# Second attention: the probabilities turned by VectorE blocks and a round trip through DRAM, with the value product one step later

**Profiler page.** How to read it: one execution, slowest core, us unless ns; L and a number is a source line. 1 busy time by engine, 2 the same in 40 slices (tenths; PEclk the granted TensorE clock), 3 DMA queues, 4 the chain that set the end, 5 groups by cost and what they waited for, 6 DMA issues and landing times. The chain is left out here.

```text
span 859.8 us, 13910 instructions
## 1 busy us (share of the span) xinstructions
PE 807.7 (94%) x5156; PEld 651.0 (76%) x5156; DVE 441.8 (51%) x807; ACT 455.9 (53%) x1164; POOL 198.9 (23%) x176
## 2 busy tenths in 40 slices
PE   5899999998599999999999999999999999889997
PEld 3655555554388888888888888888888888767775
DVE  1687788776334443444545444545444335445443
ACT  2376667676344553554464455464454365475553
POOL 3276666663101111110111111111011032200000
PEclk9999999998599999999999999999999999999999
DMA  7312122220200000000000000000000001020001
GB/s 206 75 61 69 55 73 73 73 62 26 84 27 1 1 1 2 1 1 2 1 1 1 1 0 0 0 0 0 1 1 1 1 26 38 25 98 25 1 24 49
DMA packets 27242, 25.47 MB, mean 30 GB/s; under 512 B 10160, under 2 KB 23872, under 8 KB 27200
## 3 DMA queue, kind: packets, MB, share of 16 engines
q1 hardware_dynamic: 27200, 24.90, 9.8%
HBM read 20.70 MB, written 4.19 MB: 29 GB/s over the span
## 5 line engine op out<-in xcount | busy, mean ns | idle before, releaser
L890 ACT ACTIVATE probs<-bank,nm 128x128 f32<-128x128 f32 x256 | 90.5, 366 | 221.0 <-DVE nm L972 221.0
L1028 POOL TENSOR_TENSOR probs<-probs,rinv 128x512 f32<-128x512 f32 x64 | 66.6, 1041 | 433.7 <-DVE rinv L981 433.7
L645 PE MATMUL bank<-x1h,w_hi 128*128 128x512 f32 x256 | 112.8, 441 | 5.0 <-DVE x1l L958 5.0
L645 PE MATMUL bank<-x1h,w_lo 128*128 128x512 f32 x256 | 102.1, 399 | 0.0
L645 PE MATMUL bank<-x1l,w_hi 128*128 128x512 f32 x256 | 102.0, 398 | 0.0
L513 ACT ACTIVATE pt<-ring 128x1024 f32<-128x1024 f32 x64 | 65.8, 1029 | 54.2 <-PE ring L396 52.5
L1002 DVE COPY Vv<-bank 128x512 f32<-128x512 f32 x64 | 44.3, 692 | 82.2 <-PE bank L645 82.2
L593 DVE TENSOR_REDUCE mcol<-ring 128x4 fp32r<-128x1024 f32 x64 | 77.9, 1218 | 6.8 <-PE ring L385 6.7
L645 PE MATMUL bank<-w_hi,x1h 128*128 128x256 f32 x256 | 71.9, 281 | 0.0
L962 DVE COPY pT<-ring 128x512 f32<-128x512 f32 x64 | 44.2, 690 | 53.8 <-PE ring L770 53.6
L645 PE MATMUL bank<-w_hi,x1l 128*128 128x256 f32 x256 | 71.7, 280 | 0.0
(11 more groups left out here) (160 smaller groups left out, 1746.5 us busy)
## 6 DMA issues: line engine op xcount, KB each, us to landing
stage<-in_L_cond_qkv_w_dram SPq DMA_DIRECT2D x12, 512.0 KB, 4.5
mb<-in_cond_dram SPq DMA_DIRECT2D x8, 256.0 KB, 3.9
xs<-in_x_dram SPq DMA_DIRECT2D x8, 256.0 KB, 4.3
stage<-in_L_cond_out_w_dram SPq DMA_DIRECT2D x4, 512.0 KB, 3.5
kept<-X SPq DMA_DIRECT2D x1, 2048.0 KB, 8.0
raw<-in_L_cond_ffn_w_dram SPq DMA_DIRECT2D x8, 256.0 KB, 2.8
xk<-kept SPq DMA_DIRECT2D x1, 2048.0 KB, 8.3
out_dram<-X SPq DMA_DIRECT2D x4, 512.0 KB, 2.9
```

The costliest lines, as they stand in the source:

```text
L645: last = nc.tensor.matmul(bank, w(k), x(k), start=(start and i == 0), stop=(stop and i == len(terms) - 1))
L890: last = nc.scalar.activation(probs[:, h % 2, b, :], Sb[:, b * T:(b + 1) * T], ACT.Exp, bias=nm[:, h % 2, b:b + 1], accum_out=sums[:, h % ...
L1028: pool.tensor_tensor(probs[:, h % 2, :, :], probs[:, h % 2, :, :], rinv[:, h % 2, :, None].to_broadcast([P, GB, T]), ALU.mult).then_inc(po ...
```

**Old kernel.**

| what | value |
|---|---|
| median time | 859.33 us |
| span of the profiled execution | 859.8 us |
| TensorE matmuls busy | 807.7 us, 94% |
| VectorE / ScalarE / GpSimd busy | 441.8 us (51%) / 455.9 us (53%) / 198.9 us (23%) |
| VectorE copy of the transposed probabilities to `pT` | 64 of 690 ns |
| ScalarE `oh` (one of the three ScalarE passes of 128x512 in a step) | 0.70 us |
| VectorE `ol` | 64 of 751 ns |
| DMA engines busy in the middle of the span | under a tenth |

**Computes.**

```python
x1 = _ln(x) * (1.0 + scale1) + shift1
qkv = (x1 @ qkv_w + qkv_b).reshape(Bc, Tc, 3, H, DH)        # H = 16, DH = 128
q, k, v = (qkv[:, :, 0], qkv[:, :, 1], qkv[:, :, 2])
attn = jnp.einsum('bthd,bshd->bhts', q, k) * DH ** (-0.5)
attn = jax.nn.softmax(attn, axis=-1)
attn_out = jnp.einsum('bhts,bshd->bthd', attn, v).reshape(Bc, Tc, INNER)
x = x + gate1 * (attn_out @ out_w + out_b)
x2 = _ln(x) * (1.0 + scale2) + shift2
h = jax.nn.gelu(x2 @ ffn_w1 + ffn_b1, approximate=False)
x = x + gate2 * (h @ ffn_w2 + ffn_b2)
```

**Patch.** The transposes on TensorE are left out for all units but the last. The exponentials are written in another order, such that a transpose of 32x32 blocks on VectorE (`dve.transpose`) gives in `pB` the blocks that a DMA then only has to move between partitions. SyncE writes `pB` to a DRAM tensor (256 KB), waits until it has landed, and reads it back in runs of 512 bytes into one of two `pT` buffers. The value product, and with it `oh`, `ol` and the output product, take place one step later than before: at step n they are those of unit n-2. `probs` has one buffer in place of two. The last unit keeps the TensorE transposes, and there is one more step at the end. The staging tile of the feed-forward weights becomes a part of `x1f`, and their loads are put between the steps of SyncE's list.

```diff
         V = sb(ctx, "Vv", [P, 2, GB, 2 * DH])
-        probs = sb(ctx, "probs", [P, 2, GB, T])
-        pT = sb(ctx, "pT", [P, GT])
+        probs = sb(ctx, "probs", [P, 4, GB, 32])
+        pB = sb(ctx, "pB", [P, GT])
+        pT = sb(ctx, "pT", [P, 2, 4, GB, 32])
         oh = sb(ctx, "oh", [P, GT], F32R)
         ol = sb(ctx, "ol", [P, GT], F32R)
         yg = sb(ctx, "yg", [P, KT, GT])
-        raw = sb(ctx, "raw", [P, 512])
+        raw = x1f[:, 0, :]
...
              "pool_flo"))
+        l_pw = [sem("l_pw0"), sem("l_pw1")]
+        l_pr = [sem("l_pr0"), sem("l_pr1")]
+        turned = nc.dram_tensor("turned", (2, P * GT), F32).ap()
...
+        def plain(t):
+
+            return t[:, :, :, :].rearrange("p c b a -> p (c b a)")
+
+        def landings(g, h, ahead):
+
+            return 16 * (g * (H // 2) + (h + ahead) // 2 + 1)
...
                 step(NG - 1, h)
-            for h in range(4):
+            for h in range(5):
                 step(NG, h)
...
+                def step(g, h):
+                    prev = unit(g, h, -1)
+                    if prev is not None and not (isinstance(prev, int) and prev == UN - 1):
+                        s = (h - 1) % 2
+                        wait(sp, dve_pt, prev + 1)
+                        wait(sp, l_pr[s], landings(g, h, -3))
+                        sp.dma_start(turned[s].rearrange("(p m) -> p m", p=P), pB[:, :]).then_inc(l_pw[s], 16)
+                        wait(sp, l_pw[s], landings(g, h, -1))
+                        wait(sp, pe_o, prev - 1)
+                        sp.dma_start(pT[:, s, :, :, :].rearrange("p i b q -> p i (b q)"),
+                                     turned[s].rearrange("(i k m) -> k i m", i=4, k=P)).then_inc(l_pr[s], 16)
+                    if isinstance(g, int) and g == NG - 1 and h == 0:
+
+                        sp.wait_ge(act_x1, NG)
+                        sp.wait_ge(dve_x1, NG)
+                        ffn_rows(0)
+                    if isinstance(g, int) and g == NG - 1 and h > H - 8:
+                        ffn_rows(h - (H - 8))
+
...
-                    n, prev, nxt = unit(g, h, 0), unit(g, h, -1), unit(g, h, 1)
-                    hn = (h + 1) % H
-                    if prev is not None:
-                        wait(pe, pool_p, prev + 1)
-                        wait(pe, dve_pt, prev)
...
+                    hn, ho = (h + 1) % H, (h - 2) % H
+                    if isinstance(g, int) and g == NG and h == 0:
+
+                        pe.wait_ge(pool_p, UN)
+                        pe.wait_ge(dve_m2, NG - 1)
                         for b in range(GB):
-                            last = nc.tensor.transpose(Tb[:, b * T:(b + 1) * T], probs[:, (h + 1) % 2, b, :], ident)
+                            last = nc.tensor.transpose(Tb[:, b * T:(b + 1) * T],
+                                                       plain(probs)[:, b * T:(b + 1) * T], ident)
                         last.then_inc(pe_pt, 1)
...
+                    if old is not None:
+                        if isinstance(old, int) and old == UN - 1:
+                            pe.wait_ge(dve_pt, UN)
+                        else:
+                            wait(pe, l_pr[h % 2], landings(g, h, -2))
+                        wait(pe, dve_v, old + (1 if h % 2 else 2))
+                        wait(pe, dve_ol, old)
                         for b in range(GB):
                             last = nc.tensor.matmul(Ob[:, b * T:(b + 1) * T],
-                                                    V[:, (h - 1) % H // 2 % 2, b, (h + 1) % 2 * DH:
-                                                      ((h + 1) % 2 + 1) * DH],
-                                                    pT[:, b * T:(b + 1) * T], start=True, stop=True)
+                                                    V[:, ho // 2 % 2, b, h % 2 * DH:(h % 2 + 1) * DH],
+                                                    pT[:, h % 2, :, b, :], start=True, stop=True)
...
-                    if h in (2, 3) and group(g - 1):
+                    if h in (3, 4) and group(g - 1):
 
...
+                    if old is not None:
+                        wait(pe, dve_ol, old + 1)
+                        if ho == 0:
...
                     if n is not None:
                         wait(act, dve_mx, n + 1)
-                        wait(act, pe_pt, n - 1)
+                        wait(act, dve_pt, n)
+                        direct = isinstance(n, int) and n == UN - 1
                         for b in range(GB):
-                            last = nc.scalar.activation(probs[:, h % 2, b, :], Sb[:, b * T:(b + 1) * T], ACT.Exp,
-                                                        bias=nm[:, h % 2, b:b + 1],
+                            t = slice(b * T, (b + 1) * T)
+                            last = nc.scalar.activation(plain(probs)[:, t] if direct else
+                                                        probs[:, :, b, :].rearrange("p c a -> p a c"),
+                                                        Sb[:, t] if direct else
+                                                        Sb[:, t].rearrange("p (a c) -> p a c", c=4),
+                                                        ACT.Exp, bias=nm[:, h % 2, b:b + 1],
                                                         accum_out=sums[:, h % 2, b:b + 1])
                         last.then_inc(act_ex, 1)
...
-                    if prev is not None:
-                        wait(act, pe_o, prev + 1)
+                    if old is not None:
+                        wait(act, pe_o, old + 1)
                         nc.scalar.activation(oh[:, :], Ob[:, :], ACT.Identity,
-                                             bias=qkvb[:, 2, (h - 1) % H:(h - 1) % H + 1]).then_inc(act_oh, 1)
+                                             bias=qkvb[:, 2, ho:ho + 1]).then_inc(act_oh, 1)
...
                     if prev is not None:
-                        wait(dve, pe_pt, prev + 1)
-                        dve.tensor_copy(pT[:, :], Tb[:, :]).then_inc(dve_pt, 1)
-                    if h == 1 and group(g - 1):
+                        if isinstance(prev, int) and prev == UN - 1:
+                            dve.wait_ge(pe_pt, 1)
+                            dve.wait_ge(pe_o, UN - 2)
+                            dve.tensor_copy(pT[:, (UN - 1) % 2, :, :, :].rearrange("p i b q -> p b i q"),
+                                            Tb[:, :].rearrange("p (b i q) -> p b i q", b=GB, i=4)).then_inc(dve_pt, 1)
+                        else:
+                            wait(dve, pool_p, prev + 1)
+                            wait(dve, l_pw[h % 2], landings(g, h, -2))
+                            dve.transpose(pB[:, :], probs[:, :, :, :].rearrange("p c b a -> p (c b a)")
+                                          ).then_inc(dve_pt, 1)
...
                     n = unit(g, h, 0)
                     if n is not None:
                         wait(pool, dve_ri, n + 1)
-                        pool.tensor_tensor(probs[:, h % 2, :, :], probs[:, h % 2, :, :],
-                                           rinv[:, h % 2, :, None].to_broadcast([P, GB, T]),
+                        if isinstance(n, int) and n == UN - 1:
+                            w = plain(probs).rearrange("p (b k) -> p b k", b=GB)
+                            r = rinv[:, h % 2, :, None].to_broadcast([P, GB, T])
+                        else:
+                            w, r = probs[:, :, :, :], rinv[:, h % 2, None, :, None].to_broadcast([P, 4, GB, 32])
+                        pool.tensor_tensor(w, w, r,
                                            ALU.mult).then_inc(pool_p, 1)
...
```

More of the change, by code:

```diff
@@ L730, in _, with ffn_rows @@
                 w2 = ffn_w2.rearrange("(c p) n -> p c n", p=P)
-                for i in range(8):
-                    if i:
-                        sp.wait_ge(pool_flo, i)
+                def ffn_rows(i):
+                    wait(sp, pool_flo, i)
                     k, half = divmod(i, 2)
@@ L741, in _ @@
                                      ).then_inc(l_ffn, 16)
+                def step(g, h):
[15 more added lines that the diff above has]
+                        ffn_rows(h - (H - 8))
+                for u in range(-1, UN + 1):
+                    step(u // H, u % H)
             @block.tensor
@@ L757, in step @@
                 def step(g, h):
-                    n, prev, nxt = unit(g, h, 0), unit(g, h, -1), unit(g, h, 1)
-                    hn = (h + 1) % H
-                    if prev is not None:
-                        wait(pe, pool_p, prev + 1)
-                        wait(pe, dve_pt, prev)
[L763 to L768, removed]
+                    n, old, nxt = unit(g, h, 0), unit(g, h, -2), unit(g, h, 1)
+                    hn, ho = (h + 1) % H, (h - 2) % H
+                    if isinstance(g, int) and g == NG and h == 0:
+                        pe.wait_ge(pool_p, UN)
+                        pe.wait_ge(dve_m2, NG - 1)
                         for b in range(GB):
```

(55 more changed lines are left out.)

**Effect.** Run time went down by 2.5%.

The changed kernel takes 839.42 us (837.84 to 839.82) against 859.2 us, a ratio of 0.9753 with a 95% interval of 0.9729 to 0.9776 (the ratios here are estimated from all runs and differ from the quotient of two medians, here 0.977, in the third decimal). The span of the profiled execution fell from 859.8 to 838.0 us. The prediction was 833.6 us with a range of 829 to 845 us.

The account below looks back on a forecast made before the run. The prediction took TensorE to set the time in the second attention: 859.3 us, less 63 x 0.44 = 27.7 us for the transposes, plus 2 us at the end, gives 833.6 us, with a range of 829 to 845 us.

Parts of the forecast that it names:

- The round trip in time: Second attention: probabilities written to DRAM and read back arrive before the value product two steps on, some 2 us of slack.
- The room: Second attention: from the block transpose's end at 7.6 us to the value product at 17.1 us, 9.5 us for write and read.
- the length: DRAM write and read together 7.2 us, from a 512 KB write of 2.9 us and a 256 KB load of 4.3 us.
- The block transpose: VectorE in the second attention: takes about as long as the copy it replaces, 0.69 us, ending at 7.6 us.
- The step that failed: Second attention: removing TensorE's four transposes saves 0.44 us in each of 63 steps, all on the path, 27.7 us.
- The end: End of the second attention: one more value and output product without projections exposes waits for `oh` and `ol`, 2 us.
- the forecast sum: Whole kernel: 859.3 us less 27.7 us for the transposes plus 2 us at the end, 833.6 us.

**Why the prediction was right, and where it was 5.8 us short.**

**The main cause.** The kernel is faster because TensorE, which sets the time of the second attention, no longer does four transposes in each step. A step fell from 7.84 to 7.40 us, by the 0.44 us that the transposes had occupied, in nearly all of 63 steps. With four transposes put back that nobody reads, and the block transposes, the round trip and the later value product kept, the kernel took 862.58 us, where the kernel before took 859.61 us and the changed one 839.42 us. So the gain is TensorE time alone, and moving the value product one step later gave nothing by itself: the step with the transposes put back was 7.83 us long again.

**The round trip in time.** The probabilities go to DRAM and back. The prediction gave the write and the read together 9.5 us of room and 7.2 us of length. The room was right; the length was 4.7 us (2.0 us to write, 2.7 us to read), as the prediction had taken it from a load with 4.3 us and a write of twice the size with 2.9 us. With the write done twice, a trip of 6.8 us, the ordinary step stayed at 7.40 us and the kernel took 838.0 us. The trip is hidden: in the changed kernel TensorE never waits for its data. It has one side effect, on the loads behind it in SyncE's list (below). The Trainium skill's page "DMA: Bandwidth & Descriptors", section "Anatomy of one DMA — SWDGE (gpsimd) path", puts the fixed part of a transfer at about 2.0 us and the rest at its bytes over 436 GB/s, by which an estimate for 256 KB is 2.6 us, for transfers issued in another way than here. The trace has 2.7 us for the read, near the estimate, and 2.0 us for the write, below it.

**The block transpose.** It was assumed as long as the copy that it replaces, 0.69 us, and took 0.70 us. The Trainium skill's page "VectorE: DVE Perf Modes", section "The three transpose paths", says that VectorE transposes blocks of 32x32 and not a whole 128x128; this kernel pays for the rest with DMA, and the trace shows that the payment is off the path. No run here tries a whole 128x128 on VectorE.

**The step that failed: 0.44 us from all 63 steps.** The prediction multiplied 0.44 by 63 as if every step were bound by TensorE even when it is shorter. Six were not, and together they kept 2.6 us. At the three group starts TensorE waits for `x1l`, the low part of the new group's input, from VectorE, which the transposes had covered (1.26 us). At two steps, where VectorE also normalises the rows of a group, the output product waits for `ol`, the low part of the attention output (0.49 us); in the trace of one of them `ol` ends at 452.79 and its product starts at 452.85. And one step near the end, 8.45 us long, lost 0.87 us because GpSimd and VectorE met: the loads of the feed-forward weights now stand in SyncE's list behind the round trip, so ScalarE's cast waited 1.22 us for one, and GpSimd's subtraction after it ran from 689.40 to 690.67, beside the normalisation on VectorE. There an operation of 0.16 us took 1.20 us and ended at 690.69, and all behind it came later, up to `ol`. With two staging tiles, each load one step earlier, the subtraction ended at 689.21, the stretched operation took 0.57 us and the step 7.80 us. With the write done twice, the subtraction began only at 692.13, after the normalisation; nothing was stretched, and the step took 7.41 us, although ScalarE waited longer for the loads (16.0 us in all against 5.0).

**The end.** The prediction put 2 us on one more value and output product without projections beside it. The stretch from the last scores to the feed-forward stage grew by 4.09 us, of which 2.28 us are the products themselves, which had only moved; so the true price was 1.8 us, mostly an idle wait of 1.56 us for `ol`, and this term was right. With the value product moved ahead of six feed-forward matmuls this wait fell to 0.19 us.

**What the prediction did not have.** The feed-forward stage, which the change does not touch, took 1.27 us more in the profile after, since 13 of its matmuls and not 7 ran 0.43 us apart, at the lower level of the clock, 1.2 GHz. This is not a fixed price of the change: with two staging tiles the stretch ahead of this stage was the same (22.00 us against 21.97) and only 6 matmuls were slow. The Trainium skill's page "TensorE: Matmul & The Clock Gate", section "What's actually happening", says that "the default state is throttled, and activity releases the throttle", and that the number of slow matmuls varies between runs of one kernel. By that rule, the trace agrees: TensorE was busy for 4.87 of 9.46 us before the clock fell. Steps (2.6 us), clock (1.3 us) and rounding (0.3 us), less 0.2 us each for the end and for the stretch before the first scores, make 3.8 of the 3.9 us by which the profile's gain of 21.8 us missed the 25.7 us of the forecast sum (27.7 less 2). The timed difference, 19.8 us, is another 2 us smaller than that of the spans. The clock is again the likely reason, though no kept trace shows it: the profiled execution of the kernel before, with a span of 859.8 us, had a mean granted clock of 0.981, while of thirteen other executions ten had 0.987 or 0.989 and spans of 855.3 to 857.8 us, and three had 0.981 and 859.6 to 861.6 us. Their median span is 857.4 us, and that of the changed kernel's four executions, at 0.979 to 0.983, 837.65 us, a difference of 19.75 us, as in the times. In which stretch the typical execution of the kernel before keeps its higher clock stays open.

**What to carry to other kernels.**

Where one engine binds, time taken off it in every step comes back in full only up to the next wait: go through the steps that differ (the first of a group, those with normalisation, the ones that prepare the next stage, the last ones) and ask what the removed work had covered. A long detour, here over VectorE and DRAM, cost nothing in the ordinary step once the consumer was moved one step later (the move cost 1.8 us once, at the end). Its room can be read from one step of the timeline before: from the end of the producer to the consumer's place one step later. When a queue's list gets new waits, look at what stands behind them in the same list, and follow it to the engine that works on it last: here a late load cost most where it brought a GpSimd operation beside small ones of VectorE. A number that comes out as expected does not show the way by which it was expected; the wait printed just before each engine's work does.

**What the runs showed that was not expected.**

- ScalarE's exponentials, written with a stride of 512 bytes, have records of 484 ns in place of 366 ns, but start as close to one another as before (502.33 - 501.98 = 0.35 us against 504.09 - 503.73 = 0.36 us): the longer record adds at most its own 0.12 us, once for the four.
- GpSimd's subtraction of two 128x512 tiles (1.27 to 1.30 us) held up a 128x4 VectorE operation that ran beside it: 1.20, 1.26 and 0.57 us in place of 0.16 us, each ending within 0.03 us of GpSimd's. A VectorE reduction from PSUM that overlapped such a subtraction for 0.54 us was not stretched (0.65 us). The profile's spans on GpSimd are rough, but the ends agree in all three.
- 256 KB to DRAM landed in 2.0 us in each step, and the read of it in runs of 512 bytes in 2.7 us, with a second write of the same size in each step as well (2.0 and 2.8 us).
- With four more transposes in each step, waits of 1.2 and 0.7 us for the issue of instructions appeared at one group start, in the profile of that kernel alone. Why is open; it was not tested.
